# Order of work in a four-batch gated linear attention: later batch's projections beside the current batch's chunks

## What was changed

The linear attention becomes a pipeline over batches. In step p TensorE works through the chunks of batch p, and between them it makes the projections of batch p+1 and the mean squares of batch p-1; then come the gate projections of p+1, the outputs of p-1, the transposes of p+2 and the first scores of p+1. The four groups of scores of one chunk wait once, for all masks of the chunk before, instead of once for each group. Queries, keys, values and gates get two buffers each, the carried states four, and the PSUM banks are dealt out anew; the results leave PSUM in a copy of their own (`oS`). GpSimd takes over the addition of the token bias and the carried queries. It also splits the second 16 pieces of raw expert weights, all three steps of each, during the softmax attention, where they are now loaded, four at a time; in the linear attention ScalarE and GpSimd split the other 16, four for each batch. Four constant tables are loaded later.

```diff
+    late = [
+        ("before", f(i[:, None] < i[None, :])),
+        ("ones", f(np.ones((P, P)))),
+        ("ereset", f(np.broadcast_to(e_reset.reshape(-1), (P, X * NT)))),
+        ("count", f(np.broadcast_to(i, (P, P)))),
     ]
...
+    dec = ar.take(2, TT)
+    qi = ar.take(2, TT, P)
+    sg = ar.take(2, KC, T)
+    qx = more.take(2, HPG, TT, P)
+    ka = more.take(2, TT, P)
+    kb = more.take(2, TT, P)
+    vz = more.take(2, TT, H // 2, 4, DV)
...
+    BANKS = dict(T0=6, T1=7, z1=7, gk=7, q=7, k=6, v01=7, v23=6, g0=7, g1=6, ksT=6)
+    BANKS_0 = dict(T0=6, T1=7, z1=7, gk=7, q=2, k=3, v01=0, v23=1, g0=4, g1=5, ksT=6)
+    SP, MSQ, Y, Y_LAST = 6, (7, 6), (7, 6), (4, 5)
...
+        def add_bias(b):
+            hb = s.h[:, b * TT:(b + 1) * TT, :]
+            eng.wait_ge(s.vec_in, s.vec_n)
+            eng.wait_ge(s.rows_in[b], 16 * TT)
+            eng.tensor_tensor(hb, hb, spread(s.tok_bias, 1, TT), ALU.add).then_inc(sem["hb"], 1)
...
+        def carried_queries(b):
+            lo, hi = slice(0, SUB), slice(SUB, P)
+            ei = e_in.rearrange("p (t n) -> p t n", n=P)
+            eng.wait_ge(sem["qd"], b + 1)
+            eng.wait_ge(sem["exps"], b * 3 + 1)
+            if b >= 2:
+                eng.wait_ge(sem["oT"], b - 1)
+            o.after(eng.tensor_copy(qi[:, b % 2, :, lo], qd[:, :, lo]))
+            eng.tensor_tensor(qi[:, b % 2, :, hi], qd[:, :, hi], ei[:, :, SUB - 1:SUB].broadcast_to([P, TT, SUB]),
+                              ALU.mult).then_inc(sem["qi"], 1)
...
+        def results_out(b):
+            eng.wait_ge(sem["oT"], b + 1)
+            if b:
+                eng.wait_ge(sem["og"], b * KC)
             for k in range(KC):
+                eng.activation(oS[:, k, :], oT(k), ACT.Copy).then_inc(sem["oS"], 1)
...
+        for p in range(B):
+            pre, post, two = p + 1 < B, p > 0, p + 2 < B
+            if not post:
+                high_half(0)
+                high_half(1)
+                x_out(1)
+            if pre:
+                low_rank(p + 1)
+            if post:
+                high_half(4 * p)
+            if pre:
+                log_sigmoid(p + 1)
+            if post:
+                log_squares(p - 1)
+                high_half(4 * p + 1)
+            if pre:
+                exponentials(p + 1)
+            if post:
+                one_over_rms(p - 1)
+            if pre:
+                values_out(p + 1, 0)
+                values_out(p + 1, 1)
+            high_half(4 * p + 2)
+            results_out(p)
+            high_half(4 * p + 3)
+            if pre:
+                tanh(p + 1, 0)
+                tanh(p + 1, 1)
+            squares(p)
+            if two:
+                x_out(p + 2)
+            if pre:
+                keys_out(p + 1)
+        log_squares(B - 1)
+        one_over_rms(B - 1)
...
+        def scores(b, t):
+            if t == 0:
+                eng.wait_ge(sem["qx"], b + 1)
+            if t == 0 and b == 0:
+                eng.wait_ge(sem["v"], TT)
+                eng.wait_ge(sem["kst"], 1)
+            if t or b:
+                eng.wait_ge(sem["att"], (b * TT + t) * G)
+            for i, k in enumerate((ka, kb)):
+                for g in range(G):
+                    m = eng.matmul(ps[:, g, :].rearrange("p (j n) -> p j n", j=HPG)[:, :, i * SUB:(i + 1) * SUB],
+                                   k[32 * g:32 * g + 32, b % 2, t, :],
+                                   qx[32 * g:32 * g + 32, b % 2, :, t, i * SUB:(i + 1) * SUB], start=True, stop=True)
+                    if i:
+                        m.then_inc(sem["ap"], 1)
+        def outer(b, t):
+            if t == 0:
+                eng.wait_ge(sem["ksT"], b + 1)
+                eng.wait_ge(sem["v"], (b + 1) * TT)
+            else:
+                eng.wait_ge(sem["st"], b * (TT - 1) + t)
+            eng.matmul(ps[:, SP, 0:D], ksT[:, t, :], v_of(b, t), start=True, stop=True).then_inc(sem["sp"], 1)
...
+        def outputs(b, half):
+            eng.wait_ge(sem["og"], (b + 1) * KC)
+            if b + 2 < B:
+                eng.wait_ge(sem["sg"], (b + 2) * KC + half + 1)
+            at = (Y_LAST if b + 1 == B else Y)[half]
...
+        transposes(0, 1)
+        transposes(0, 0)
+        gate_low(0)
+        gate_up(0)
+        queries(0)
+        keys(0)
+        values(0, 0)
+        values(0, 1)
+        gates(0, 0)
+        gates(0, 1)
+        keys_up(0)
+        scores(0, 0)
+        for p in range(B):
+            pre, post, two = p + 1 < B, p > 0, p + 2 < B
+            if pre and post:
+                gate_low(p + 1)
+            outer(p, 0)
+            weighted(p, 0)
+            if pre and post:
+                gate_up(p + 1)
+            outer(p, 1)
+            scores(p, 1)
+            outer(p, 2)
+            if post:
+                mean_squares(p - 1, 0)
+                mean_squares(p - 1, 1)
+            weighted(p, 1)
+            scores(p, 2)
+            carried(p, 1)
+            if not post:
+                transposes(1, 1)
+                transposes(1, 0)
+                gate_low(1)
+                gate_up(1)
+            elif pre:
+                queries(p + 1)
+                keys(p + 1)
+            weighted(p, 2)
+            scores(p, 3)
+            carried(p, 2)
+            if not post:
+                queries(1)
+                keys(1)
+            if pre:
+                values(p + 1, 0)
+                values(p + 1, 1)
+            weighted(p, 3)
+            carried(p, 3)
+            if pre:
+                gates(p + 1, 0)
+                gates(p + 1, 1)
+            if post:
+                outputs(p - 1, 0)
+                outputs(p - 1, 1)
+            if two:
+                transposes(p + 2, 1)
+                transposes(p + 2, 0)
+            if pre:
+                scores(p + 1, 0)
+                keys_up(p + 1)
+        for k in range(KC):
+            mean_squares(B - 1, k)
+        outputs(B - 1, 0)
+        outputs(B - 1, 1)
...
+        def masked(b, t):
+            for g in range(G):
+                n = (b * TT + t) * G + g
+                eng.wait_ge(sem["ap"], n + 1)
+                if n >= G:
+                    eng.wait_ge(sem["used"], n - G + 1)
+                eng.tensor_tensor(att[:, g, :, :], ps[:, g, :].rearrange("p (j n) -> p j n", j=HPG),
+                                  spread(c("upto"), 1, HPG), ALU.mult).then_inc(sem["att"], 1)
+        def own_state(b, t):
+            eng.wait_ge(sem["sp"], b * (TT - 1) + t + 1)
+            if t == 0:
+                eng.tensor_tensor(state[:, 1, :], ps[:, SP, 0:D], c("headblock"), ALU.mult).then_inc(sem["st"], 1)
+                return
+            o.after(eng.tensor_tensor(dstate, ps[:, SP, 0:D], c("headblock"), ALU.mult))
+            eng.wait_ge(sem["st"], b * (TT - 1) + t)
+            eng.scalar_tensor_tensor(state[:, t + 1, :], state[:, t, :], dec[:, b % 2, t:t + 1], dstate,
+                                     ALU.mult, ALU.add).then_inc(sem["st"], 1)
...
+        for p in range(B):
+            pre, post, two = p + 1 < B, p > 0, p + 2 < B
+            masked(p, 0)
+            own_state(p, 0)
+            if pre and post:
+                gate_bias(p + 1)
+            own_state(p, 1)
+            own_state(p, 2)
+            masked(p, 1)
+            if not post:
+                moments(1)
+                layernorm(1)
+                masked(0, 2)
+                gate_bias(1)
+            if two and not post:
+                moments(2)
+            if pre:
+                decay_sums(p + 1)
+            if two and post:
+                moments(p + 2)
+            if post:
+                masked(p, 2)
+            if pre:
+                queries_and_keys(p + 1)
+            else:
+                first_moments()
+            masked(p, 3)
+            if post:
+                normalise(p - 1)
+            if pre:
+                queries_by_head(p + 1)
+            if two:
+                layernorm(p + 2)
+            if pre:
+                gate(p + 1, 0)
+                gate(p + 1, 1)
+            if post:
+                add_outputs(p - 1, 0)
+                add_outputs(p - 1, 1)
+            if not pre:
+                first_normalised()
+        normalise(B - 1)
+        add_outputs(B - 1, 0)
+        add_outputs(B - 1, 1)
...
+        def weight_halves(n):
+            if n % RAW == 0:
+                eng.wait_ge(s.raw_in[n // RAW], 16 * RAW)
+            raw, halves = s.w_slot(n + 1), s.w_slot(n).bitcast(F16).rearrange("p (a n) -> p a n", a=2)
+            o.after(eng.tensor_scalar(raw, raw, W_SCALE, None, ALU.mult))
+            o.after(eng.tensor_copy(halves[:, 0, :], raw))
+            o.after(eng.tensor_tensor(halves[:, 1, :], raw, halves[:, 0, :], ALU.subtract))
...
+            if -1 <= u < U - 1:
+                for n in range(2):
+                    weight_halves(X * KC + 2 * (u + 1) + n)
...
+        s.load_raw_experts(eng, range(X * KC, X * KC + RAW))
         for u in range(-1, U):
```

(153 more changed lines are left out.)

316 lines of the change are left out of this document (136 added, 180 removed).

## The program it belongs to

```python
h = embedding(tokens)                          # 4 x 512 tokens, D = 256
# 1. gated linear attention, 16 heads, key width 8, value width 16
x = layernorm(h)
q, k, v = x @ Wq, x @ Wk, x @ Wv
gk = log_sigmoid(x @ Wgk1 @ Wgk2 + bgk2) / 16
for t in range(T):                             # a scan over time, for each head
    S = S * exp(gk[t])[:, None] + k[t][:, None] * v[t][None, :]
    o[t] = (q[t] * 8 ** -0.5) @ S
g = x @ Wg
h = h + (rmsnorm_per_head(o) * gnw * g * sigmoid(g)) @ Wo
# 2. softmax attention, 16 heads of 16, then a mixture of 8 experts, the best 2 of each token
h = h + block(layernorm(h))
```

## Baseline

| | |
|---|---|
| median of 3 runs | 861.56 us (861.39 to 873.77) |
| profiled execution, its own time | 858.62 us |
| its span | 856.8 us |
| PE (TensorE) busy | 669.3 us, 78% |
| DVE (VectorE) busy | 454.2 us, 53% |
| ACT (ScalarE) busy | 374.8 us, 44% |
| POOL (GpSimd) busy | 318.2 us, 37% |
| mean granted TensorE clock | 0.881 of full |

### Its profile

One profiled execution on the slowest core, in us unless ns is written; L12 is line 12 of the kernel. 1 busy time (PEld: TensorE's weight loads), 2 busy tenths in 40 slices (PEclk: granted clock), 3 DMA queues, 4 the chain that ended last, 5 costly groups with the idle time before them and its releaser, 6 DMA issues. The chain is left out here.

```text
span 856.8 us, 15797 instructions
## 1 busy us (share of the span) xinstructions
PE 669.3 (78%) x5571; PEld 442.1 (52%) x5572; DVE 454.2 (53%) x865; ACT 374.8 (44%) x680; POOL 318.2 (37%) x377
## 2 busy tenths in 40 slices
PE   0788889778857677787887877402999999999995
PEld 0354555545534344453544534301677777777774
DVE  2273763837646477558548432486444444444442
ACT  0554547436432456655656545354333333333331
POOL 3443050320607132351341300146355655555553
PEclk9967969779788599999999888655999999999999
DMA  7950000000000000001000112172132222222322
GB/s 205 391 207 1 1 1 1 1 0 1 2 1 1 1 2 2 2 2 53 6 2 25 52 26 75 59 152 75 23 48 38 39 47 37 45 41 37 48 38 26
DMA packets 32466, 38.81 MB, mean 45 GB/s; under 512 B 8240, under 2 KB 26304, under 8 KB 32416
## 3 DMA queue, kind: packets, MB, share of 16 engines
q1 hardware_dynamic: 22912, 25.78, 9.7%
q0 software_dynamic: 9504, 12.35, 8.5%
HBM read 28.59 MB, written 9.45 MB: 44 GB/s over the span
## 5 line engine op out<-in xcount | busy, mean ns | idle before, releaser
L1567 PE MATMUL psum<-w_gate_up,scratch 128*128 x936 | 148.2, 315 | 1.1 <-DVE scratch L1617 1.0
L1171 DVE TENSOR_REDUCE scratch<-psum 128x2 f16<-128x768 f32 (+3 forms) x88 | 93.8, 1126 | 44.6 <-PE psum L922 44.4
L1567 PEld LDWEIGHTS psum<-w_gate_up,scratch 128*128 128x128 f16 x936 | 91.0, 98 | 49.2 <-issue 2.8
L784 ACT ACTIVATE scratch<-psum 128x1024 f32<-128x1024 f32 (+1 forms) x96 | 85.2, 887 | 38.8 <-PE psum L949 38.5
L224 POOL TENSOR_TENSOR w_gate_up<-w_gate_up 128x704 f16<-128x704 f32 x32 | 48.7, 1522 | 141.2 <-ACT w_gate_up L295 141.2
L1545 PE MATMUL psum<-scratch 128*128 x663 | 78.8, 273 | 2.2 <-DVE scratch L1645 2.2
L1600 ACT ACTIVATE scratch<-psum 128x352 f32<-128x352 f32 x78 | 36.1, 463 | 91.4 <-PE psum L1567 91.4
L1636 DVE SCALAR_TENSOR_TENSOR scratch<-psum,scratch 128x352 f32<-128x352 f32 x78 | 40.9, 525 | 64.6 <-ACT scratch L1600 64.6
L686 POOL TENSOR_TENSOR scratch<-scratch 128x256 f32<-128x256 f32 x32 | 23.2, 725 | 130.4 <-DVE scratch L1161 130.3
L1522 POOL DMA_INDIRECT out_y<-scratch,target x39 | 63.1, 1619 | 17.9 <-issue 11.3
L1545 PEld LDWEIGHTS psum<-scratch 128*128 128x128 f16 x663 | 64.6, 98 | 9.8 <-issue 2.5
(11 more groups left out here) (216 smaller groups left out, 1227.7 us busy)
## 6 DMA issues: line engine op xcount, KB each, us to landing
w_gate_up<-in_wg SPq DMA_DIRECT2D x16, 352.0 KB, 10.2
w_gate_up<-in_wu SPq DMA_DIRECT2D x16, 352.0 KB, 11.0
n<-in_wd SPq DMA_DIRECT2D x40, 128.0 KB, 2.4
tokens<-n SPq DMA_DIRECT2D x4, 512.0 KB, 3.2
out_y<-h SPq DMA_DIRECT2D x4, 512.0 KB, 4.1
n<-in_wd SPq DMA_DIRECT2D x16, 64.0 KB, 2.4
scratch<-tokens,source POOLq DMA_INDIRECT x39, 2.8
scratch<-weights,pick POOLq DMA_INDIRECT x39, 2.3
```

Of the source, the lines that this page charges most:

```text
L784: eng.activation(pT[:, g // 2 % 2, 2 * i:2 * i + 2, 0:w], ps[:, slot:slot + 2, 0:w], ACT.Exp)\
L1171: eng.tensor_reduce(mxn[:, :, a0:a0 + n, t], of_heads, AX.X, ALU.max, negate=True).then_inc(sem["mx"], 1)
L1567: m = eng.matmul(ps[:, 2 * u + which, 0:HH], xT[:, r, a, k, :], w[:, bass.ds(e * KC + k, 1), b, u * HH:(u + 1) * HH] .rearrange("p a n -> ...
```

## Measured

Change in run time: -5.4%.

The changed kernel takes 816.96 us (median of 4 runs, 815.81 to 821.18) against 861.82 us before: ratio 0.9457, 95% interval 0.9368 to 0.9545, so 5.4% faster.

The account below looks back on a forecast made before the run. The prediction took TensorE, busy but waiting, to lead the linear attention. From 861.6 us it took 35 for three steps and 3 for the last chunks, added 1 for the tail and 3 for late stacks: 828 us, range 808 to 851.

Parts of the forecast that it names:

- TensorE leads but waits: Linear attention, 20 to 251 us: TensorE is busy 45.25 of a batch's 54.6 us; the remaining 9.4 us are waits.
- A step was forecast at 43 us: Linear attention: 38 us of work and 5 of waits a step, 11.5 less than before, three times: 35 us.
- a later start: Start of the linear attention: forecast to change little, with no time charged.
- 7 us less work by grouped scores: Linear attention: grouped scores save 3 x 2.8 = 8 us of TensorE's busy time a batch; perhaps 1 comes back.
- 4.4 us less waiting by filling: Linear attention: next batch's projections fill the masks' time, 2.7 us a chunk; waits of 9.4 us become 5 a step.
- Chunks of the last batch and the tail: End of linear attention: last chunks (28 us) 3 us less; tail (15 us) 1 more for two copies of the results.
- The weights in the softmax attention: Sixteen pieces move to GpSimd, 3.5 to 4 us each, 60 in all, into its waits for VectorE; 3 us charged.
- The strongest way to the other side: In-order queues lock each other: steps stay near 50 us, late stacks and weight loads lengthen softmax attention 15 us: 862 us.

## Afterwards

### Why the prediction was right, though not all of its reasons

The main cause of the 45 us is that the next batch's queries, keys and values now fill the time in which TensorE waited for VectorE's masks. With them behind all four chunks, and all else in place (but VectorE's products with them, which had to follow), the kernel took 841.0 us instead of 817.8. The traces of these two kernels put 16.9 of the 21.8 us that the three steps differ by at the value products, which wait for the masks, and 3.0 at the ends of the steps, where VectorE's other order can show. Laid out as a ladder, each rung a run: before 861.8 us; with half of the weight pieces moved out of the stage 857.9; with the scores of a chunk issued as one group 845.1; with the overlap of batches but queries, keys and values behind the chunks 841.0; with these between the chunks 817.8. That is 4, 13, 4 and 23 us. The first rung is uncertain: beside the 857.9 the kernel before had a median of 867.1 us. The rungs also depend on their order: grouping was worth 9 to 10 us once the overlap was there.

- "TensorE leads but waits": right. In the second step it was busy 36.6 of 40.7 us, against 45.25 of 54.6.
- A step was forecast at 43 us: the steps took 45.8, 40.7 and 33.8, 120.3 us together against 129 forecast (118.9 in a second profiled execution). The term was mis-sized because it took all steps as alike: in the first, TensorE still waited 4.4 us for the layer norm of the next batch ahead of its transposes, the last has none to make for a further batch, and TensorE ran at the full granted clock in it. Against these 8.7 us stand 1.7 us of a later start, which was forecast not to change much (first scores at 46.3 us, 44.6 before), and the 2.6 us of the last batch below. The rest of the 11 us by which the sum was off is scatter between executions: the spans of the two of the kernel after, 819.4 and 813.9 us, are 37.4 and 42.9 us below the one before, where 34 were forecast.
- The step was made up of 7 us less work by grouped scores and 4.4 us less waiting by filling: this is the step of the argument that failed. Busy time did fall, by 8.7 us in the second step, but it was not worth that. In the old order the same grouping took 5.7 us from TensorE's busy time in a batch and 2.7 from the batch, and TensorE stood 1.86, 1.70 and 0.94 us ahead of value products instead. The 2.8 us that each group of scores was to save compared 3.98 us at a granted clock of 0.50 with 1.15 us at 1.00; scores without a wait took 2.09 us at 0.50, so only 1.9 us were waits. And those waits were counted as work: the 16 records of a chunk's scores are 374 ns each with and without waits between them (median, full clock), but cover 2.92 us when each group waits for its mask and 1.15 when none does. Grouping makes such a wait visible; what takes it away is other work in it. So all that shortens waits, forecast at 13 us (3 steps of 4.4), was worth 27 (4 by the overlap and 23 by the filling), and grouping, forecast at 21 us in the three steps, was worth 9 to 13 in all. That the two errors nearly cancelled is luck.
- Chunks of the last batch and the tail, 41 us forecast (28 - 3, and 15 + 1): 43.6 measured, 2.6 more; the outputs of the batch before alone took 6.57 us there at a lower granted clock (0.56), 2.9 more than in the step before (3.69). In the second execution they took 3.72 us, and the whole stretch 41.8.
- The weights in the softmax attention, 3 us forecast for stacks that come late: right in size, not in its reason. The stage took 2.8 us more in one profiled execution and 0.2 in the other (2.2 to 3.1 in five other runs with the moved pieces), and TensorE's idle time in it was 70.3 us before and 70.3 and 70.5 after (69.3 to 71.0 in the five), so next to nothing of it was a wait for late stacks; the rest is matmuls that took longer, for a reason that stays open. GpSimd's work on a piece was 4.3 us where 3.5 to 4 were forecast (68 in all), and it went into its waits for VectorE (130 us, then 99). Left out of the prediction was what the pieces gave back where they came from: 1.1, 2.6 and 1.1 us in the first three batches of the old order, since two tiny operations for the next layer norm had stood behind them in GpSimd's queue.
- The strongest way to the other side, queues that lock each other: a step's end does have such a wait, 3.16 us for the gate ahead of the outputs, but not more. With the outputs put ahead of the gates it only moved (818.3 us), so that part of the order is free.

About the granted clock: in the second batch it rose from 0.80 to 0.97 with the grouping alone, in the old order, and with the overlap it was 0.85, 0.96 and 1.00 in the three steps. The eight output products of a batch took 6.57 us at a mean of 0.56, so most of it at the lower level (1.2 GHz), and 3.69 us at 1.00, the full one (2.4 GHz). What came before does not tell the two apart: behind a wait of 2.69 us they took 6.57 us in one execution and 3.72 in another, and behind 3.16 and 3.17 us 5.38 and 3.69. How much of the whole gain is the clock and how much is the waits wasn't separated by a run. For the filling the traces give a bound: without it the three steps ran at 0.82, 0.94 and 0.96, with it at 0.85, 1.00 and 1.00. Worked out from these shares and the steps' lengths, TensorE spent some 14 us less at the lower level, so by this estimate at most 7 of the 21.8 us are the clock's; idle time alone fell by 12.9 us. The Trainium skill, in "TensorE: Matmul & The Clock Gate", section "Part 1: The HAM clock gate (the "warmup" mystery)", has the array at half rate by default until activity releases it; by that rule denser work pays twice, and from the old order to the overlap the rise agrees in its direction (0.81 at 83% busy in a batch before, 0.96 at 90% in the second step). With the grouping alone the two figures part: the batch at 0.80 was 86% busy (44.89 of 52.0 us), the one at 0.97 was 79% (39.18 of 49.3), where the busy time of the first has the waits of its paced scores in it.

### What to carry to other kernels

Before you count on work falling away, ask whether it is work: matmuls whose groups each wait for another engine can show as busy, and a part of their time comes back as idle time elsewhere unless independent work stands behind them. Compare two durations of the same matmuls only after reading the granted clock of both. Put pieces of the next batch's projections, as long as the other engine's turn, between producer and consumer of each chunk, rather than all at the end (3.6 us here; VectorE's turn was 2.5 us of masks, and up to 5.5 us of work for other batches ahead of them). And look at what stands in a helper engine's queue behind bulk work: here two operations of 1.3 us were late behind eight pieces that were not needed until much later.

### What the runs showed of the hardware

Matmuls of 32 rows on four different row groups ran together: 16 records of 256 float32 columns took 1.15 us, and 16 records of 256 columns on all 128 rows took 3.62 us in the same step, 3.1 times as long. The Trainium skill, in "TensorE: Matmul & The Clock Gate", section "Part 3: Packing small matmuls — row/col tiling", gives 3.07 times for four row groups with 512 columns; the trace agrees. The same 16 records took up to 2.92 us at the full granted clock with the overlap kept and each group behind its own mask; at a granted clock of 0.50 they took 2.09 us without waits and 3.98 with them, in the kernel before. So waits between the groups undo most of the packing.

TensorE's granted clock went up while its busy share went down (0.80 at 86%, 0.97 at 79%), by the order of the same instructions alone. The Trainium skill says in the note at the head of "Perfetto Trace Analysis" that matmul busy time is "a bad metric" for the distance to the roofline, since matmuls are pipelined. The records here show one form of it: 16 of them with a median of 374 ns each fill 1.15 us when issued together and 2.92 us with 1.7 us of waits between them, without any idle time shown.

On GpSimd the multiplication of 128x704 float32 by a constant took 1.98 us, the cast of the same size to float16 0.77 us and the subtraction of two operands 1.52 us; ScalarE's scaled copy of the same size took 0.77 us in the kernel before.
